# Two batches at a time, the product with I+W^T from 7 half-size block products, B and the bias added in the output banks

### What is the reference?

```
# x: (128 batches, C=128, T=1024) fp32
x = x + einsum('bct,bcd->bdt', x, w[subject]) + bias[subject][:, :, None]   # w: (8, 128, 128), bias: (8, 128)
H = einsum('btd,od->bto', x, W)                                             # W: (1024, 1024)
xa = einsum('btd,brd->btr', x, A[adapter])                                  # A: (8, 16, 1024)
delta = einsum('btr,bor->bto', xa, B[adapter]) * scaling[adapter]           # B: (8, 1024, 16)
x = x + H + delta
```

### What does the change do?

Batches go in pairs. The two batches of a pair (E, O) are stacked as rows, T is cut into two halves, and W into four quarters of 512 x 512. The 2 x 2 block product is worked out by seven block products of (128 x 512) by (512 x 512), where there were eight; the operands of five of the seven are sums or differences of blocks. POOL makes the sums of x (three sums and one difference per pair), the sums of W are made once in the setup by VectorE and POOL, and the results are put together by VectorE and POOL on the way out of the banks. The 16 columns of A ride beside four of the seven products. B, the scaling, v and the bias are prepared once, stored to DRAM, and loaded again per batch as a block of 99 rows, which is multiplied into the output banks behind the product with I+w.

```diff
-    PASSES = [(HI, HI), (HI, LO), (LO, HI)]
-    # wide product of a batch: 8 chunks x 3 passes x 3 banks (272, 256, 512 columns)
+    # seven products, 4 chunks x 3 passes x 2 halves of a bank pair (272 or 256, and 256 columns)
+    CHAIN = [X, Y, Z, X, Z, Y, Z]
+    FIRST = [True, True, True, False, False, False, False]
+    WIDES = [0, 2, None, 1, None, None, 3]
+    NARROWS = [None, None, 0, None, 1, 2, None]
+    STATIONARY = [A11, S1, S2, A12, A21, S4, A22]
+    MOVING = [B11, B11, B11, B21, B12, B22, B21]
+
+    # POOL, per pair
+            def sums(j):
+                pool.wait_ge(x_loaded[O_], 16 * (j + 1))
+                nc.gpsimd.tensor_tensor(S1, A21, A22, ALU.add).then_inc(s_ready, 1)
+                pool.wait_ge(x_loaded[E_], 16 * (j + 1))
+                pool.wait_ge(s_ready, 4 * j + 1)
+                nc.gpsimd.tensor_tensor(S2, S1, A11, ALU.subtract).then_inc(s_ready, 1)
+                nc.gpsimd.tensor_tensor(A21, A11, A21, ALU.subtract).then_inc(s_ready, 1)
+                pool.wait_ge(s_ready, 4 * j + 2)
+                nc.gpsimd.tensor_tensor(S4, A12, S2, ALU.subtract).then_inc(s_ready, 1)
+            def body(j, more=True):
+                low_a4(j)
+                add_identity(j)           # two 128 x 128 adds
+                if more:
+                    sums(j + 1)
+                s15(j)                    # s5 = s5 + s1, 128 x 512
+                low_n(j, 0)
+                low_n(j, 1)
+                if more:
+                    difference_of_a(j + 1)
+                    low_a(j + 1)
+
+    # DVE, the results of a pair
+            def make_u2(j):               # after product 2
+                plus(quarters(u2[:, :]), of_chain(Z), quarters(s1[:, :])).then_inc(u2_ready, 1)
+            def make_c22(j):
+                dve.wait_ge(done, N * j + 5)
+                dve.wait_ge(s15_ready, j + 1)
+                plus(quarters(s5[:, :]), of_chain(Z), quarters(s5[:, :])).then_inc(c22_ready, 1)
+            # make_c12 and make_c21 likewise, after products 5 and 6
+
+    # PE
+            def chunk(i, k):
+                banks = BANKS[CHAIN[i]]
+                for n, (a, b) in enumerate(PASSES):
+                    for h in range(2):
+                        if WIDES[i] is None:
+                            moving = w_narrow[:, NARROWS[i], k, b, Q * h:Q * (h + 1)]
+                            width = Q
+                        else:
+                            moving = w_wide[:, WIDES[i], k, b, (0, Q + RANK)[h]:(Q + RANK, WIDE)[h]]
+                            width = (Q + RANK, Q)[h]
+                        last = nc.tensor.matmul(banks[:, h, 0:width], xs[:, i, a, k, :], moving, ...)
+            # product 4 waits for u2, product 6 for c22 (they fill bank pair Z again)
+            def z(j, p):                  # y times I+w: replaces the transpose
+                for n, (a, b) in enumerate(PASSES):
+                    last = nc.tensor.matmul(OUT[0:STACK, p, 0:D], y[:, p, a, 0:STACK], n_now[:, p, b, :], ...)
+            def output(j, n, parts):      # four per pair
+                for m, (gs, ns) in enumerate(PASSES):
+                    nc.tensor.matmul(OUT[:, b, :], n_now[:, p, ns, :], g[:, which, gs, :], ...)
+                pe.wait_ge(b_loaded[p], 16 * 5 * parts)
+                nc.tensor.matmul(OUT[:, b, :], zt[0:ROWS, p, :], b_now[0:ROWS, p, HALF * h:HALF * (h + 1)], ...)
+
+    # setup, per operand of W: high parts (ACT), low parts (DVE), before its product
+            for i in range(N):
+                ready(0, i, first=True)
+                for k in range(KC):
+                    pe.wait_ge(w_lo, 2 * i + k // 2 + 1)
+                    chunk(i, k)
+    # after the seventh: v is summed, split and sent through DRAM
+            pe.wait_ge(v_lo, 1)
+            z(0, E_)
+            sp.wait_ge(v_kept, 48)
+            load_b(0, E_)
```

More of the change, by code:

```diff
@@ L113, in conditional_residual @@
[L113 to L123, removed]
@@ L126, in conditional_residual @@
+        raw_w = sb("raw_w", [P, CHUNKS, O], FP32, early)
+        early.close()
+        o_sb = sb("o_sb", [D, 2, O], FP32)
+        b_now = sb("b_now", [P, 2, O], F32R)
+        g = sb("g", [C, 4, 2, HALF], F32R)
+        psum = [ctx.enter_context(nc.psum_tensor(f"bank{i}", [P, 2, 512], FP32)) for i in range(4)]
+        BANKS = psum[0:3]
+        OUT = psum[3]
         index_loaded = sem("index_loaded")
-        small_loaded = sem("small_loaded")
+        x_loaded = [sem(f"x_loaded{p}") for p in range(2)]
@@ new lines, in _ @@
+            sp.wait_ge(b_kept, 48)
+            sp.wait_ge(v_kept, 48)
+            sp.wait_ge(bias_kept, 48)
+            load_b(0, E_)
+            load_b(0, O_)
+            next_x(2, E_)
+            def body(j, more=True):
+                if more:
+                    next_x(j + 1, O_)
+                    sp.wait_ge(a4_lo, j + 1)
+                    load_a(j + 1)
+                sp.wait_ge(n_lo, 2 * j)
+                load_n(j)
+                for p in range(2):
+                    sp.wait_ge(out_done, 4 * (j - 1) + 2 * p + 2)
+                    load_b(j, p)
+                    store(j - 1, p)
@@ L251, in _ @@
+            with sp.Fori(1, PAIRS - 2) as j:
+                body(j)
+                next_x(j + 2, E_)
+            body(PAIRS - 2)
+            body(PAIRS - 1, more=False)
+            for p in range(2):
+                store(PAIRS - 1, p)
+            for p in range(2):
+                sp.wait_ge(stored[p], 16 * PAIRS)
         @block.gpsimd
         def _(pool):
-            nc.gpsimd.memset(ident[:, :], 0.0).then_inc(ident_zero, 1)
-            pool.wait_ge(ident_zero, 1)
+            nc.gpsimd.memset(ident[:, :], 0.0).then_inc(masked, 1)
@@ new lines, in difference_of_a, with add_identity, low_n @@
+            def difference_of_a(j):
+                pool.wait_ge(a_loaded, 32 * (j + 1))
+                nc.gpsimd.tensor_tensor(a_raw[:, 3], a_raw[:, 3], a_raw[:, 2], ALU.subtract).then_inc(a_diff, 1)
+            def add_identity(j):
+                pool.wait_ge(n_loaded, 32 * (j + 1))
+                for p in range(2):
+                    nc.gpsimd.tensor_tensor(n_raw[:, p, :], n_raw[:, p, :], ident[:, :], ALU.add).then_inc(n_diag, 1)
+            def low_n(j, p):
+                pool.wait_ge(n_hi, 2 * j + p + 1)
+                nc.gpsimd.tensor_tensor(n_now[:, p, LO, :], n_raw[:, p, :], plain(n_now[:, p, HI, :]), ALU.subtract).then_inc(n_lo, 1)
@@ new lines, in diagonal @@
+            def diagonal(h, k):
+                block_ = raw_w[:, k, P * k:P * (k + 1)]
+                nc.gpsimd.tensor_tensor(block_, block_, ident[:, :], ALU.add).then_inc(diag_added, 1)
+            pool.wait_ge(ident_ready, 1)
+            pool.wait_ge(w_loaded[0], 16)
+            for k in range(KC):
+                diagonal(0, k)
+            sums(0)
+            difference_of_a(0)
+            low_a(0)
+            pool.wait_ge(w_loaded[2], 16)
+            for k in range(KC, CHUNKS):
+                diagonal(1, k)
@@ new lines, in _, with body @@
+            low_a4(0)
+            add_identity(0)
+            s15(0)
+            low_n(0, 0)
+            low_n(0, 1)
+            pool.wait_ge(w_lo, 2 * N)
+            nc.gpsimd.memset(plain(b_now[:, :, :]), 0.0).then_inc(b_cleared, 1)
+            sums(1)
+            difference_of_a(1)
+            low_a(1)
+            def body(j, more=True):
+                low_a4(j)
[5 more added lines that the diff above has]
+                low_n(j, 1)
+                if more:
+                    difference_of_a(j + 1)
+                    low_a(j + 1)
@@ new lines, in high_w @@
+            def high_w(i):
+                for h in range(2):
+                    if i == 0:
+                        act.wait_ge(diag_added, 2 * h + 2)
+                    if i == 1:
+                        act.wait_ge(t_ready[0], h + 1)
+                    if i == 2:
+                        act.wait_ge(t_ready[1], h + 1)
+                    if i == 3:
+                        act.wait_ge(w_loaded[3], 16)
+                    if i == 4:
+                        act.wait_ge(t_ready[2], h + 1)
+                    if i == 6:
+                        act.wait_ge(t_ready[3], h + 1)
+                    parts = pieces_of(i, HI)
+                    for n, (to, col, width) in enumerate(parts):
+                        last = copy(to[:, 2 * h:2 * h + 2], MOVING[i][:, 2 * h:2 * h + 2, col:col + width])
+                        last.then_inc(w_hi, 1) if n == len(parts) - 1 else None
@@ new lines, in _ @@
+            high_x(0, 4)
+            high_w(4)
+            keep_s5(0)
+            high_x(0, 5)
+            high_w(5)
+            high_w(6)
+            high_x(0, 6)
+            high_a4(0)
+            high_n(0, 0)
+            high_n(0, 1)
+            act.wait_ge(b_scaled, 1)
+            act.wait_ge(w_lo, 2 * N)
+            copy(rounded(o_sb[:, HI, :]), raw_ab[:, :]).then_inc(b_hi, 1)
+            high_y_even(0)
+            high_c11(0)
```

(231 more changed lines are left out.)

760 lines of the change are left out of this document (352 added, 408 removed).

### Where does the old version spend its time?

How to read it: one execution, slowest core, us unless ns; L and a number is a source line. 1 busy time by engine, 2 the same in 40 slices (tenths; PEclk the granted TensorE clock), 3 DMA queues, 4 the chain that set the end, 5 groups by cost and what they waited for, 6 DMA issues and landing times.

```text
span 1748.0 us, 30961 instructions
## 1 busy us (share of the span) xinstructions
PE 1729.6 (99%) x10560; PEld 1543.5 (88%) x10561; DVE 582.5 (33%) x932; ACT 374.9 (21%) x915; POOL 153.2 (9%) x536
## 2 busy tenths in 40 slices
PE   6999999999999999999999999999999999999999
PEld 5888888888888888888888888888888888888887
DVE  5433333332333233333323332333333333323333
ACT  4122212121212221222212121212222121212122
POOL 4000000000000000000000000000000000000000
PEclk9999999999999999999999999999999999999999
DMA  8111221221122112212211221122112212211221
GB/s 217 73 73 72 85 83 72 79 88 73 72 84 84 72 72 84 84 72 74 88 77 72 82 86 72 72 84 84 72 72 86 82 72 77 91 72 72 84 84 48
DMA packets 39436, 141.68 MB, mean 81 GB/s; under 512 B 4851, under 2 KB 4853, under 8 KB 39413
## 3 DMA queue, kind: packets, MB, share of 16 engines
q1 hardware_dynamic: 39428, 141.59, 22.4%
HBM read 72.89 MB, written 67.11 MB: 80 GB/s over the span
## 4 chain that ended last, share of the span: by engine, by line
PE 97%; DMA 1%; SPq 1%; ACT 0%; DVE 0%; issue 0%; POOL 0%; DVEq 0%
PE bank L509 83%; PE bank L542 10%; PE bank L531 3%; SPq L217 1%; DMA v<-wt_dram 0%; PE bank L524 0%; DMA lora_b<-lora_b 0%; DMA lora_b<-g 0%; PE bank L580 0%; ACT wide L349 0%; ACT g L333 0%; SPq L207 0%; POOL v L263 0%; DVE o_sb L473 0%; DVE g L461 0%
## 5 line engine op out<-in xcount | busy, mean ns | idle before, releaser
L509 PE MATMUL bank<-wide,x 128*128 128x272 f32 (+2 forms) x9216 | 1518.8, 322 | 3.2 <-DVE wide L431 3.2
L509 PEld LDWEIGHTS bank<-wide,x 128*128 128x128 f32 x9216 | 1343.6, 188 | 152.2 <-issue 3.8
L461 DVE TENSOR_TENSOR g<-bank,g 128x256 fp32r<-128x256 f32 (+1 forms) x384 | 185.3, 510 | 699.8 <-ACT g L381 698.4
L473 DVE SCALAR_TENSOR_TENSOR o_sb<-v,bias_now,bank 128x512 f32<-128x512 f32 x256 | 182.1, 745 | 266.1 <-PE bank L542 266.0
L368 ACT ACTIVATE y<-bank,scale_now 128x16 fp32r<-128x16 f32 x256 | 56.5, 271 | 692.3 <-PE bank L509 692.3
L542 PE MATMUL bank<-g,narrow_now 128*128 128x512 f32 x768 | 198.9, 394 | 0.7 <-DVE g L461 0.7
L381 ACT ACTIVATE g<-bank 128x256 fp32r<-128x256 f32 (+1 forms) x384 | 147.5, 456 | 174.7 <-PE bank L531 174.7
L542 PEld LDWEIGHTS bank<-g,narrow_now 128*128 128x128 f32 x768 | 144.1, 188 | 29.2 <-DVE g L461 1.2
L401 DVE TENSOR_TENSOR x<-x_raw,x 128x1024 fp32r<-128x1024 f32 x128 | 157.0, 1227 | 33.2 <-ACT x L323 33.1
L275 POOL COPY scale_now<-scale_all 128x1 f32 x128 | 24.1, 188 | 1429.1 <-DVE o_sb L473 1429.1
L371 ACT ACTIVATE yt<-bank 80x128 fp32r<-80x128 f32 x128 | 35.0, 274 | 483.8 <-PE bank L524 483.8
(11 more groups left out here) (40 smaller groups left out, 72.5 us busy)
## 6 DMA issues: line engine op xcount, KB each, us to landing
x_raw<-xt_dram SPq DMA_DIRECT2D x128, 512.0 KB, 3.2
out_dram<-o_sb SPq DMA_DIRECT2D x127, 512.0 KB, 2.6
v<-wt_dram SPq DMA_DIRECT2D x8, 512.0 KB, 9.1
lora_b<-g SPq DMA_DIRECT2D x16, 64.0 KB, 6.9
raw_a<-at_dram SPq DMA_DIRECT2D x1, 512.0 KB, 3.5
o_sb<-bt_dram SPq DMA_DIRECT2D x1, 512.0 KB, 7.3
raw_n<-w_dram SPq DMA_DIRECT2D x1, 512.0 KB, 13.8
lora_b<-lora_b SPq DMA_DIRECT2D x1, 512.0 KB, 7.1
```

What stands on the lines that cost most here:

```text
L461: nc.vector.tensor_tensor(g[:, LO, o:o + width], G_BANKS[p][i][:, at_col:at_col + width], plain(g[:, HI, o:o + width]), ALU.subtract).then ...
L473: nc.vector.scalar_tensor_tensor(o_sb[:, p, half], flat(v[:, bass.ds(a, 1), half]), bias_now[:, p:p + 1], OUT_BANKS[h][:, :], ALU.mult, AL ...
L509: last = nc.tensor.matmul(G_BANKS[p][i][:, 0:width], x[:, p, xs, k, :], wide[:, ws, k, col:col + width], start=(k == 0 and n == 0), stop=( ...
```

### What were the times without the change?

| what | value |
| --- | --- |
| time, median of 3 runs (lowest, highest) | 1750.07 us (1749.65, 1753.19) |
| span of the profiled execution | 1748.0 us |
| PE busy | 1729.6 us, 99% |
| weight loads busy | 1543.5 us, 88% |
| DVE / ACT / POOL busy | 582.5 / 374.9 / 153.2 us |
| chain that ended last: PE | 97% (L509 83%, L542 10%, L531 3%) |
| granted TensorE clock, mean | 0.999 |
| HBM traffic over the span | 80 GB/s |

### What was predicted before the run?

The prediction took TensorE's matmul issue to bound the kernel: 54 us of setup + 63 pairs x 24.5 us + 10 us of drain = 1608 us, 1612 us with small waits. The range was 1592 to 1650 us.

### Did it help?

Faster: a run takes 6.5% less time than it did.

The changed kernel takes 1637.11 us, median of four runs (1636.18 to 1637.36), against 1750.86 us of the kernel before, also the median of four runs. The ratio is 0.9348, with a 95% interval of 0.9335 to 0.9361. The profiled execution spans 1635.3 us.

What follows compares the result with a forecast made beforehand.

Steps and rivals of the forecast that it cites:

- TensorE sets the time: Steady pairs: TensorE's matmul issue bounds the kernel, at 24.5 us a pair, 2.3 less than two batches before.
- Nothing else should hold it: Steady pairs: no other engine makes TensorE wait; POOL's sums, the longest side chain, make 12 us of 24.5.
- The rival: POOL's five 512-column adds take 16.6 us, c22 comes 2.8 us late, pairs take 27.3 us, total 1785 us; slower: 0.06.
- The setup: Start until the second pair runs freely: 54 us of loss, pair 0 and v's way through DRAM included.
- small waits: Allowance on top of the summed terms, taking the forecast from 1608 to 1612 us.
- loading: Setup: about 10 us of loading before VectorE's work.
- low parts of W: Setup: VectorE makes low parts of seven 2048-column operands at 1354 ns per 1024, 19 us.
- differences of W: Setup: two differences of W on VectorE, 5 us.
- The drain: End of the kernel, after the pairs: about 10 us.

### Why was the prediction right, and where it missed?

The main cause of the measured outcome is that a pair of batches costs TensorE 24.5 us of issue where two batches cost 26.8 us, and that this comes from the eighth block product that is left out. It shows in the run that makes one product twice: 2.87 us more per pair, 1818.06 us in all, slower than the kernel before at 1750.9 us. That pair, 27.38 us, is 0.6 us dearer than two batches of the kernel before, so the product left out gives more than the whole gain of a pair. Over 64 pairs the shorter pair is worth some 144 us by the prices of the traces; about 31 us of that are given back at the two ends, mostly in the setup (the ends without any pair are 1635.3 - 64 x 24.51 = 66.7 us now, and were 1748.0 - 128 x 13.38 = 35.4 us, with 13.38 us for a batch in the middle of the old trace).

- **TensorE sets the time, and a pair costs 24.5 us.** Right: the measured pair is 24.51 us. The prices came from the last batch of the kernel before, which runs its banks one after another and so shows 256, 272 and 512 columns apart. They held within 3% where most of the matmuls are: 119.8 ns at 256 columns where 118 was taken, and 121 ns for the mean of a 272 and a 256 where 124.5 was taken. A 272 alone is 122.7 ns by difference where 131 was taken; this 0.4 us too much and the 0.2 us too little at 256 columns partly cancel, and that the sum came within 0.1 us is in part luck.
- **"Nothing else should hold it", with POOL busy 12 of 24.5 us.** The forecast of no wait held, and POOL's busy time too (10.98 us in 24.5). The reason given for it did not hold, and that nothing waited was partly luck, by a margin of 0.7 us. What counts is the loop over all engines and not POOL's busy time: the last result of a pair, the low part of A, the reload of n (I+w of each batch), POOL's adds, c22 (the block of results that must leave its banks before the seventh product), and again the last result. It was some 23.8 us long, worked out from the run with one more add, and so 0.7 us under TensorE's 24.5 us. One further unused POOL add of 128 x 512 cost 67 us (1704.03 us). With that add still there, and only the load of n issued ahead of the second load of x and the loads of A, the time was 1635.48 us. So the changed kernel was nearer to a much smaller gain than the prediction knew. A side chain has to be followed from the event that starts it. The start assumed for POOL's five 512-column adds was about 7 us into the pair. It was about 11 us: the first begins at 901.47 us and the pair at about 890.5 us, because POOL waits for n, whose loads are issued behind four others.
- **The rival: POOL's adds at the disturbed price of 831 ns for 128 columns, and 1785 us.** It did not happen: the five adds of 512 columns took 1.3 to 1.75 us each, not 3.3 us. That a longer POOL chain makes c22 late was right, though. With four more adds a pair, TensorE waited 3.14 us for c22 in the pair looked at, and the time was 1986.63 us.
- **The setup, put at 54 us.** This term of the sum was sized wrong: it took 81.7 us, 27.7 us more. Less the 4 us that had been set aside for small waits, this is 23.7 us, and the span of 1635.3 us lies 23.3 us above 1612. The time stayed in the range because that reached up to 1650 us. The sum's named parts (loading 10, low parts of W 19, differences of W 5, x 5) make 39 us; the other 15 us had no row behind them. The low parts of W took 28.3 us on VectorE (18.5 for the wide and 9.8 for the narrow operands) where 19 were forecast, and those of the first pair's x took 8.0 us where 5 were forecast; the differences of W were right (5.2 us). VectorE also had 1.8 us of column sums of A and 1.9 us of scaling of B. Then came waits that the sum did not hold: 9.5 us ahead of the seventh product, where c22 stood in VectorE's queue behind parts of the next pair's x, 2.4 us for v, and 4.5 us until B and the bias were back from DRAM. Behind the 9.5 us wait the 24 matmuls of the seventh product took 5.4 us, at a granted clock of 0.50 to 0.55, where 24 such matmuls take 2.91 us in a steady pair. With POOL's sums of W cut to two columns (two operands then differ) the same low parts took down to half as long and 8.0 us were saved (1629.11 us). With c22 moved ahead in the queue the 9.5 us shrank to 0.4 us, but the wait for v grew to 10.8 us, since v came only 3.4 us earlier, and 2.8 us were saved (1634.34 us).
- **The drain, 10 us.** Right: 9.5 us.

VectorE's subtraction on two operands in SBUF takes 0.69 us for 512 columns alone, and took longer when POOL was at work. Both timelines of the changed kernel, VectorE first:

```profile
907.80 1.53 DVE L611 TENSOR_TENSOR xs<-x_raw,xs 128x512 fp32r<-128x512 f32 x1
909.26 0.68 DVE L614 TENSOR_TENSOR s<-bank,s 128x512 f32<-128x512 f32 x1
```
```profile
907.50 1.29 POOL L348 TENSOR_TENSOR s<-s 128x512 f32<-128x512 f32 x1
908.75 1.33 POOL L369 TENSOR_TENSOR n_now<-n_raw,n_now 128x128 fp32r<-128x128 f32 x2
```

The subtraction issued at 907.80 us ends at 909.33 us, 0.54 us after POOL's add ends at 908.79 us; the next one, with one operand in a bank, keeps its 0.68 us beside POOL. The Trainium skill, in SBUF — State Buffer, section "Who interferes with whom", says that a VectorE instruction with two SBUF inputs contends with a GpSimd (POOL) instruction that reads SBUF, that the access is an exclusive lock and the order of issue decides who blocks, and that a VectorE instruction with at most one SBUF input, outside the modes that use two ports, does not contend. The trace agrees: the subtraction that came 0.30 us after POOL's add ended behind it, though 0.54 us behind and not the full 0.69 us.

### What carries over to other kernels?

Where TensorE's issue sets the time, price each matmul by its width from a stretch of the old trace where one width runs alone, and count; that gave the pair to within 0.1 us of 24.51 us, two small misses partly cancelling. Do not take an engine's idle share for slack: walk the loop from one round's last result through buffers, reloads and queues to the next round's, and compare its length with the round (about 23.8 against 24.5 us here). A kernel of 64 rounds also needs its setup counted on the engine that does the splitting, at the price it has beside its neighbours, and with every queue order and DRAM round trip in it.

### What did the runs show of the hardware that was not expected?

- Loads queued one behind another cost their place. The reload of 2 x 64 KB of n lands 1.9 us after its issue, and yet POOL sat 7.0 us waiting for it in every pair. The DMA queue's own timeline of the changed kernel:

```profile
895.05 1.51 SPq L231 DMA_DIRECT2D a_raw<-at_dram  x2
897.48 1.50 SPq L237 DMA_DIRECT2D n_raw<-w_dram  x2
```

  Two loads at an address read from a tile take 1.5 us from the start of the first issue to the end of the second, and 0.9 us more pass before the next two.
- A wait of TensorE can cost more than itself: behind waits of 3.14 us (four more POOL adds) and 10.8 us (c22 moved ahead) the matmuls ran near half speed (2.97 us for twelve against 1.63 us; 4.07 us for 18 against 2.23 us, at a granted clock of 0.50). Where another wait follows, this need not show: with c22 moved ahead the next wait, for B, was 1.9 us shorter, and the gain was 2.7 us behind it. In the steady pairs with four more adds it seems to have cost about 0.7 us a pair (30.15 us, against an estimate of 29.4 us from the loop and the adds alone).
- In the kernel with one more POOL add, hardly any wait is in TensorE's rows (0.34 and 0.17 us are the longest of the pair that was looked at), though every pair is 1.07 us longer. Over the run the two waits that recur in nearly every pair add up to 31.5 us of the 67 us; the rest stands in no row's idle time. So a loop that is a little too long does not show as one culprit.
